# Cross-attention with routed experts on one core: the loads and steps ahead of the slot loop in another order

### What is the reference?

```python
# x (32, 100, 128), ctx_1024 (32, 1444, 128), 16 heads of 8
def xattn(query, ctx):                       # query = layernorm(x)
    q = (query @ Wq.T + bq);  k = (ctx @ Wk.T + bk);  v = (ctx @ Wv.T + bv)   # split into heads
    scores = einsum('bhtd,bhsd->bhts', q, k) / sqrt(8) + causal   # the mask leaves only the first 100 of the context
    attn = softmax(scores)
    return einsum('bhts,bhsd->bhtd', attn, v) @ Wo.T + bo
x = x + xattn(layernorm(x), ctx_1024)
z = layernorm(x) * ln_g + ln_b
probs = softmax(z @ rW + rb)                 # 8 experts, the best two of each token, weights renormalised
out = x + sum over the two experts of w_e * (gelu(z @ W1[e] + b1[e]) @ W2[e] + b2[e])
```

### Which lines change?

V's and O's weights and their biases are loaded by ScalarE's queue right behind K's, not by SyncE's behind the first loads of K and Q. The bias row is made right after the context's transposes. The first normalised x is made by ScalarE, not by VectorE. The first transposed x and the first Q use two banks of the sums instead of the spare bank. For every group SyncE waits for Q's written parts only ahead of the Q rows, not ahead of K's blocks, and the K rows are loaded ahead of Q's blocks. GpSimd builds the row of ones and the denominators' mask, and does the scalars of group 1, earlier.

```diff
--- before.py
+++ after.py
@@ -88,7 +88,8 @@
         return found
-    SPARES = [(-1, w, 0) for w in ("cT", "k", "k low", "xT", "q", "q low", "v")]
+    SPARES = [(-1, w, 0) for w in ("cT", "k", "xT", "k low", "q", "q low", "v")]
     TURNS = []
     for s in range(LAST_SLOT + 1):
@@ -285,6 +286,12 @@
         block = ctx.enter_context(nc.Block())
+        def spare_bank(what, g):
+            if g == 0 and what in ("xT", "q", "q low"):
+                return BANK_ND + int(what != "xT")
+            return BANK_SPARE
         y_back_rows = y_list.rearrange("(k t b) c -> k t b c", k=2, t=T)
         def load_back(eng, g, k):
@@ -336,27 +343,36 @@
                 sp.wait_ge(spare_emptied, spare_number("q low", g))
                 write_part(g, q_part, q_split, Q_PARTS, 1, q_written)
-            def load_pair(g, m, split_rows, rows, split_blk, blk, loaded):
-                sets = slice(PAIR * m, PAIR * m + PAIR)
+            def load_blocks(g, m, split, blk, loaded):
                 for j in range(HS):
-                    src = split_blk[g % 2].rearrange("(n j) r t -> j r n t", j=HS)[j][:, sets]
-                    sp.dma_start(blk[32 * j:32 * j + 32, sets, j].bitcast(F32), src).then_inc(loaded[m], 16)
-                src = split_rows[g % 2].rearrange("(n j) r t -> (j r) n t", j=HS)[:, sets]
-                sp.dma_start(rows[:, sets].bitcast(F32), src).then_inc(loaded[m], 16)
+                    src = split[g % 2].rearrange("(n j) r t -> j r n t", j=HS)[j][:, PAIR * m:PAIR * m + PAIR]
+                    sp.dma_start(blk[32 * j:32 * j + 32, PAIR * m:PAIR * m + PAIR, j].bitcast(F32), src
+                                 ).then_inc(loaded[m], 16)
+            def load_rows(g, m, split, rows, loaded):
+                src = split[g % 2].rearrange("(n j) r t -> (j r) n t", j=HS)[:, PAIR * m:PAIR * m + PAIR]
+                sp.dma_start(rows[:, PAIR * m:PAIR * m + PAIR].bitcast(F32), src).then_inc(loaded[m], 16)
             def load_scores_side(g, m):
                 wait(sp, scores_ready, (g - 1) * UNITS + BG * PAIR * (m + 1))
                 if g == 0:
                     sp.wait_ge(blk_zeroed, 2 * m + 1)
-                load_pair(g, m, q_split, q_rows, k_split, k_blk, s_loaded)
+                load_blocks(g, m, k_split, k_blk, s_loaded)
+                if m == 0:
+                    sp.wait_ge(q_written, (g + 1) * 16 * len(Q_PARTS))
+                load_rows(g, m, q_split, q_rows, s_loaded)
             def load_shifted_side(g, m):
                 wait(sp, st_ready, (g - 1) * UNITS + BG * PAIR * (m + 1))
+                load_rows(g, m, k_split, k_rows, t_loaded)
                 if g == 0:
                     sp.wait_ge(blk_zeroed, 2 * m + 2)
-                load_pair(g, m, k_split, k_rows, q_split, q_blk, t_loaded)
+                load_blocks(g, m, q_split, q_blk, t_loaded)
             load_x(0)
             sp.dma_start(wq_sb[:], wq_t).then_inc(wq_loaded, 16)
@@ -368,14 +384,8 @@
                 if g > 0:
                     load_shifted_side(g - 1, 1)
                 sp.wait_ge(k_written, (g + 1) * 16 * len(K_PARTS))
-                sp.wait_ge(q_written, (g + 1) * 16 * len(Q_PARTS))
                 load_scores_side(g, 0)
                 load_shifted_side(g, 0)
-                if g == 0:
-                    sp.dma_start(wv_sb[:], wv_t).then_inc(wo_loaded, 16)
-                    sp.dma_start(cols[:, 2:3], bv).then_inc(wo_loaded, 16)
-                    sp.dma_start(wo_sb[:], wo_t).then_inc(wo_loaded, 16)
-                    sp.dma_start(bo_sb[:], bo).then_inc(wo_loaded, 16)
                 if g + 2 < G:
                     load_x(g + 2)
                 load_scores_side(g, 1)
@@ -503,8 +513,12 @@
             def spare(what, g):
-                wait(pe, spare_emptied, spare_number(what, g) - 1)
-                dst = ps[:, BANK_SPARE]
+                if g == 0 and what in ("xT", "q", "v"):
+                    pe.wait_ge(spare_emptied, spare_number({"xT": "cT", "q": "xT", "v": "k low"}[what], 0))
+                else:
+                    wait(pe, spare_emptied, spare_number(what, g) - 1)
+                dst = ps[:, spare_bank(what, g)]
                 if what == "cT":
                     pe.wait_ge(c_loaded[g % 2], 16 * (g // 2 + 1))
                     for b in range(BG):
@@ -536,24 +550,24 @@
             pe.wait_ge(ident_built, 1)
             spare("cT", 0)
+            pe.wait_ge(wo_loaded, 64)
+            nc.tensor.matmul(ps[0:1, BANK_ND, 0:C], cols[:, 2:3], wo_sb[:], start=True, stop=True
+                             ).then_inc(ob_ps, 1)
             pe.wait_ge(wk_loaded, 32)
             spare("k", 0)
             pe.wait_ge(ident_built, 2)
-            spare("k low", 0)
-            spare("xT", 0)
-            pe.wait_ge(wq_scaled, 1)
-            spare("q", 0)
-            spare("q low", 0)
-            pe.wait_ge(masks_built, 1)
-            pe.wait_ge(maxima_zeroed, 1)
-            pe.wait_ge(wo_loaded, 64)
-            spare("v", 0)
-            pe.wait_ge(const_built, 1)
-            nc.tensor.matmul(ps[0:1, BANK_ND, 0:C], cols[:, 2:3], wo_sb[:], start=True, stop=True
-                             ).then_inc(ob_ps, 1)
             pe.wait_ge(ob_summed, 1)
             nc.tensor.matmul(ps[0:T, BANK_ND + 1, 0:C], ones_row[:], ob_row[:], start=True, stop=True
                              ).then_inc(ob_spread, 1)
+            spare("xT", 0)
+            spare("k low", 0)
+            pe.wait_ge(wq_scaled, 1)
+            pe.wait_ge(ob_ready, 1)
+            spare("q", 0)
+            spare("q low", 0)
+            spare("v", 0)
+            pe.wait_ge(masks_built, 1)
+            pe.wait_ge(maxima_zeroed, 1)
             for s in range(LAST_SLOT + 1):
                 if s < ALL:
                     scores(s)
@@ -568,7 +582,7 @@
                     if slot == s:
                         spare(what, of)
                 if s == PV_LAG:
-                    pe.wait_ge(ob_ready, 1)
+                    pe.wait_ge(spare_emptied, spare_number("v", 0))
                 if 0 <= s - PV_LAG < ALL:
                     weighted_values(s - PV_LAG)
@@ -619,11 +633,15 @@
             act.dma_start(cs[:, 0], ctx_1024[0:BG, 0:T, :].rearrange("b s c -> s b c")).then_inc(c_loaded[0], 16)
             act.dma_start(wk_sb[:], wk_t).then_inc(wk_loaded, 16)
             act.dma_start(cols[:, 1:2], bk).then_inc(wk_loaded, 16)
+            act.dma_start(wo_sb[:], wo_t).then_inc(wo_loaded, 16)
+            act.dma_start(cols[:, 2:3], bv).then_inc(wo_loaded, 16)
+            act.dma_start(bo_sb[:], bo).then_inc(wo_loaded, 16)
+            act.dma_start(wv_sb[:], wv_t).then_inc(wo_loaded, 16)
             def empty(what, g):
                 act.wait_ge(spare_filled, spare_number(what, g))
-                src = ps[:, BANK_SPARE]
+                src = ps[:, spare_bank(what, g)]
                 if what == "cT":
                     last = nc.scalar.copy(c_t[:], src[:, 0:NT])
                 elif what == "xT":
@@ -670,7 +688,7 @@
             def apply_first(g, half):
                 act.wait_ge(ln1_step, g * LN1_STEPS + LN1_STEPS)
-                wait(act, spare_filled, spare_number("xT", g - 1))
+                wait(act, spare_filled, spare_number("xT", g - 1) if g > 0 else 0)
                 for b in (2 * half, 2 * half + 1):
                     last = nc.scalar.activation(xn[:, b], x_all[:, BG * g + b], ACT.Identity,
                                                 bias=ln1[:, 3, b:b + 1], scale=ln1[:, 1, b:b + 1])
@@ -688,21 +706,23 @@
                     last.then_inc(zn_ready, 1)
             empty("cT", 0)
-            act.wait_ge(wk_loaded, 32)
-            empty("k", 0)
-            empty("k low", 0)
             act.wait_ge(wq_loaded, 32)
             nc.scalar.mul(wq_sb[:], wq_sb[:], QSCALE).then_inc(wq_scaled, 1)
             nc.scalar.mul(bqs[:], cols[:, 0:1], QSCALE).then_inc(bq_scaled, 1)
+            act.wait_ge(x_loaded[0], 16)
+            apply_first(0, 0)
+            apply_first(0, 1)
+            act.wait_ge(wk_loaded, 32)
+            empty("k", 0)
+            empty("xT", 0)
+            empty("k low", 0)
+            act.wait_ge(ob_spread, 1)
+            nc.scalar.copy(ob_sb[:], ps[0:T, BANK_ND + 1, 0:C]).then_inc(ob_ready, 1)
             act.wait_ge(bq_scaled, 1)
-            empty("xT", 0)
             empty("q", 0)
             empty("q low", 0)
             act.wait_ge(v_zeroed, 1)
             empty("v", 0)
-            act.wait_ge(ob_ps, 1)
-            act.wait_ge(ob_spread, 1)
-            nc.scalar.copy(ob_sb[:], ps[0:T, BANK_ND + 1, 0:C]).then_inc(ob_ready, 1)
             apply_first(1, 0)
             apply_first(1, 1)
             for s in range(LAST_SLOT + 1):
@@ -921,19 +941,14 @@
             first_stats(0)
             first_variances(0)
-            dve.wait_ge(ln1_step, LN1_STEPS)
-            for b in range(BG):
-                last = nc.vector.tensor_scalar(xn[:, b], x_all[:, b], ln_mv[:, 0, b, 0:1], ln1[:, 1, b:b + 1],
```

(16 more changed lines are left out.)

### What did one profiled run look like?

How to read it: one execution, slowest core, us unless ns; L and a number is a source line. 1 busy time by engine, 2 the same in 40 slices (tenths; PEclk the granted TensorE clock), 3 DMA queues, 4 the chain that set the end, 5 groups by cost and what they waited for, 6 DMA issues and landing times.

```text
span 428.4 us, 10022 instructions
## 1 busy us (share of the span) xinstructions
PE 303.0 (71%) x3288; PEld 215.3 (50%) x3288; DVE 250.4 (58%) x762; ACT 225.0 (53%) x527; POOL 220.3 (51%) x332
## 2 busy tenths in 40 slices
PE   3308999999999998999999893421079899983000
PEld 1105566666666666566666562421058788763000
DVE  3402465758788688696888974537425555542073
ACT  2104589789786885985976743120056556641000
POOL 7891010331234826818537376686607777777500
PEclk9999999999999999998999997555569999998555
DMA  3588779999795994975667210101123433431066
GB/s 89 153 207 193 200 192 236 250 245 296 183 283 133 220 290 119 266 217 142 195 168 194 79 27 16 28 22 34 37 65 102 108 109 96 113 92 37 9 250 201
DMA packets 61666, 63.16 MB, mean 147 GB/s; under 512 B 9792, under 2 KB 58436, under 8 KB 61616
## 3 DMA queue, kind: packets, MB, share of 16 engines
q1 hardware_dynamic: 53278, 53.11, 47.2%
q0 software_dynamic: 5120, 6.69, 5.2%
q10 hardware_dynamic: 3218, 2.73, 1.9%
HBM read 40.00 MB, written 23.40 MB: 148 GB/s over the span
## 4 chain that ended last, share of the span: by engine, by line
POOL 27%; PE 25%; issue 22%; DMA 13%; DVE 5%; SPq 4%; ACT 3%; POOLq 0%; DVEq 0%; ACTq 0%
POOL z_list L1206 14%; DMA z_in<-z_list 6%; PE ps L498 4%; PE ps L589 4%; PE ps L438 3%; PE ps L601 3%; DMA k_blk<-y_list 3%; POOL y_list L1251 2%; PE ps L479 2%; POOL ln L1173 2%; POOL ln L1181 2%; PE ps L482 2%; PE ps L581 1%; POOL x_all L1213 1%; DMA z_list<-rows_out,row_at 1%
## 5 line engine op out<-in xcount | busy, mean ns | idle before, releaser
L803 DVE TENSOR_REDUCE maxima<-ps 100x4 fp32r<-100x400 f32 x128 | 72.7, 568 | 49.9 <-PE ps L438 49.0
L660 ACT ACTIVATE probs<-ps 100x400 f32<-100x400 f32 x128 | 64.7, 505 | 40.9 <-PE ps L482 39.6
L1206 POOL DMA_INDIRECT z_list<-rows_out,row_at x64 | 64.9, 1013 | 20.3 <-issue 17.6
L654 ACT COPY ps<-causal 100x400 f32<-100x400 f32 x126 | 63.5, 504 | 4.2 <-DVE maxima L803 4.0
L438 PE MATMUL ps<-k_blk,q_rows 128*100 128x400 f32 x128 | 57.7, 451 | 4.2 <-ACT ps L654 4.1
L498 PE MATMUL ps<-probs,v_all 100*32 100x100 f32 x1024 | 49.5, 266 | 0.0
L1225 POOL TENSOR_TENSOR attn_t<-nd,r_den 128x200 f32<-128x200 f32 x16 | 9.8, 612 | 75.3 <-DVE r_den L821 75.3
L479 PE MATMUL ps<-shifts,picks 116*100 116x400 f32 x128 | 48.4, 378 | 0.0
L498 PE MATMUL ps<-probs,den_mask 100*32 100x100 f32 x1024 | 46.5, 254 | 0.0
L482 PE MATMUL ps<-q_blk,k_rows 128*100 128x400 f32 x128 | 45.1, 353 | 0.0
L737 ACT ACTIVATE z_cols<-ps,cols 128x256 f32<-128x256 f32 x32 | 18.1, 565 | 48.1 <-PE ps L581 48.1
(11 more groups left out here) (182 smaller groups left out, 553.1 us busy)
## 6 DMA issues: line engine op xcount, KB each, us to landing
k_split<-k_part SPq DMA_DIRECT2D x32, 200.0 KB, 4.4
q_split<-q_part SPq DMA_DIRECT2D x32, 200.0 KB, 3.4
k_blk<-k_split SPq DMA_DIRECT2D x64, 100.0 KB, 3.6
q_rows<-q_split SPq DMA_DIRECT2D x16, 400.0 KB, 4.9
q_blk<-q_split SPq DMA_DIRECT2D x64, 100.0 KB, 2.8
k_rows<-k_split SPq DMA_DIRECT2D x16, 400.0 KB, 5.1
z_in<-z_list SPq DMA_DIRECT2D x32, 132.0 KB, 2.3
x_all<-in_x SPq DMA_DIRECT2D x8, 200.0 KB
```

Of the source, the lines that this page charges most:

```text
L654: nc.scalar.copy(ps[0:T, BANK_S + s % 2, 0:NT], causal[:].bitcast(F32).rearrange("p j t -> p (j t)")).then_inc(bank_masked, 1)
L660: nc.scalar.activation(probs[:, s % 4].rearrange("p j t -> p (j t)"), ps[0:T, BANK_ST + s % 2, 0:NT], ACT.Exp).then_inc(exped, 1)
L803: nc.vector.tensor_reduce(maxima[:, N % 2, at:at + HS], ps[0:T, BANK_S + s % 2, 0:NT].rearrange("p (j t) -> p j t", j=HS), AX_X, ALU.max). ...
L1206: pool.indirect_dma_start(z_list, bass.IndirectOffsetOnAxis(row_at[:, BG * k + b:BG * k + b + 1], 0), rows_out[:, g % 2, k, b], None).then ...
```

### What were the times without the change?

| | |
|---|---|
| time before, median of three (lowest to highest) | 431.28 us (429.08 to 433.96) |
| profiled execution, own time | 430.35 us |
| its span | 428.4 us |
| PE busy | 303.0 us (71%) |
| DVE busy | 250.4 us (58%) |
| ACT busy | 225.0 us (53%) |
| POOL busy | 220.3 us (51%) |

### What was predicted before the run?

The prediction took the start-up chain before the slot loop as the bound: slots start 9 us earlier, late loads cost 1 to 1.5 us, net gain 7.8, so 431.3 - 7.8 = 423.5 us, 8 times in 10 between 420.5 and 427.

### What happened to the run time?

Run time went down by 1.1%.

| | before | after |
|---|---|---|
| median of 10 | 429.4 us (426.92 to 433.96) | 425.0 us (422.80 to 425.68) |
| profiled execution: its time / span | 430.35 / 428.4 us | 423.42 / 421.8 us |
| first score product (slot 0) starts | 36.54 us | 26.77 us |
| ratio after / before | | 0.9893 (95% interval 0.986 to 0.9925) |

The kernel is 1.1% faster, 4.6 us by the ratio (429.4 x 0.0107). The execution traced before took 0.95 us more than its median and the one traced after 1.6 us less, so the two traces end further apart than the medians. In the chain of waits of the changed kernel (start, length, what) the weights land at 9.06 us, the bias row's two short products (L554, L560) stand early in it and V's product not at all, and the Q rows are issued as soon as Q's parts are written. These lines answer to the earlier trace rows.

The account below looks back on a forecast made before the run.

Parts of the forecast that it names:

- faster by over 1%: Whole kernel: the outcome that the change gains more than 1%, given a chance of 0.87.
- The start: Before the slot loop: Q's parts near 16.5 us, writes landed near 22.2, Q rows about 27; slots start 9 us earlier.
- making xn (the normalised x) faster: Start-up on ScalarE: xn takes 1.65 us instead of 4.57, yet Q's parts come no earlier.
- The mechanism of what is given back: Slot loop: SyncE clears lists until about 38.3 us, group 1's K part is ready near 32, slots 14 and 16 wait.
- The step that failed: Slots 14 and 16: late loads cost 1 to 1.5 us of wait.
- a net of 7.8 us: Whole kernel: net gain of 7.8 us after what late loads give back.
- loads 5 to 6 us earlier: SyncE's later loads in the slot loop: they gain only some 5 to 6 us of the 9.
- 2 us to spare: Slots 14 and 16 before the change: SyncE's later loads had about 2 us to spare.
- the rest of the lead: From 51 us on TensorE is busy 173.6 of 184 us, so an earlier start should be kept unless loads run late.
- The base: Whole kernel before the change: 431.3 us, from which the gain of 7.8 us was subtracted.

### Why was the prediction right, and where its sum was off?

The prediction was 423.5 us with a range of 420.5 to 427 and 0.87 for faster by over 1%; 425.0 was measured, 4.6 us (3.2 to 6.0) less than before, by a ratio of 0.9893.

**The main cause.** The gain comes from loading V's and O's weights early, so that V's product and the bias row no longer stand between the weights' landing and the first slot. Before, SyncE issued the weights behind ten loads of K and Q; they landed at 32.29 us, V's product ran at 32.53, the bias row behind it, and the first score product started at 36.54. With only these loads moved to ScalarE's queue and the constants for the bias row and the denominators built early, it started at 29.01, and the kernel took 424.76 us, 0.9883 of before; the whole change gave 0.9893 and, in a second measurement, 0.987, which the intervals (some 0.5% to either side) can't tell from it. The loads alone gave only 0.9959: TensorE then waited 11.2 us for GpSimd's last constant. So the early constants have to come with the early loads. What the other parts of the change add to the time is within the noise: they started the slots 2.2 us earlier still.

**The start: right.** The prediction put the weights at 8.4 us, Q's first part at 16.5, its writes' landing at 22.2 and the first score product near 27, 9 us earlier. Measured: 9.06, 16.79, 22.6 and 26.77, 9.8 us earlier. In particular it was right that making xn (the normalised x) faster, 1.65 us instead of 4.57, brings no earlier Q: K's product now waits for the weights and started at 9.62 instead of 7.04, and K, the transposed x, K's low part, the bias copy and Q stand in one line behind it. With xn left on VectorE and only weights and constants moved, Q's first part came at 17.05, with the whole change at 16.79 and 17.03. By the Trainium skill ("DMA: Bandwidth & Descriptors", section "Issuing engines are not separate DMA queues") DMAs of different issuing engines run on the same 16 DMA engines and interleave, so that another issuer saves only the issuing time. Whether the weights' earlier loads delay the others is not shown here: VectorE could start on x at 4.82 us before and at 5.45 to 5.86 in six traces with the loads moved, but at 4.52 in the seventh, with the same four loads under way.

**The mechanism of what is given back: right.** It was said that SyncE, busy with clearing the lists to about 38.3 us, would send group 1's loads late, and that TensorE would wait at slots 14 and 16. SyncE was busy to 37.66, and that this came so near to 38.3 is partly luck: the stores began 1.5 us later, as forecast, and with their 5.50 us of before would have ended at 39.0, but took 4.13. Group 1's K part, ready from 31.0, was written from 37.70, and from one score product to the next slots 15 and 16 took 2.37 and 2.62 us instead of 1.2 (the wait forecast for slot 14 stands between the products of 14 and 15). With the lists cleared at 9.4 to 13.6 us both took 1.2 us and the kernel took 419.6 us, 0.9782 of before: the late clearing is what holds the early start back in the slots.

**The step that failed: its size, and a net of 7.8 us.** The sum had 1 to 1.5 us for late loads and nothing else. In one trace they cost 2.6 us, in another of the same kernel 1.1. Its terms were a start 9 us earlier, loads 5 to 6 us earlier and 2 us to spare. Measured, the start was 9.8 and 9.7 us earlier in the two traces. The Q rows that slot 16 needs were issued at 53.93 before and landed near 59.2, 1.7 us ahead of the product; in the changed kernel they landed near 53.7 and 52.0, so 5.5 and 7.2 us earlier. That leaves 2.6 and 0.8 us of wait: the landing of these loads differs more between executions than the sum allowed.

```profile
53.93 0.43 SPq L345 DMA_DIRECT2D q_rows<-q_split  x1
```

In the slots behind them nothing more was lost; in one trace 1.3 us even came back at slot 32, where the kernel before had a wait. But the sum also let the rest of the lead pass untouched to the end. From slot 120 to the end of the span it shrank from 8.6 to 6.6 us in one trace and from 9.1 to 6.9 in the other; the medians lie lower still, at 4.4 and 6.0 us. Of this tail about 0.8 us is one store of rows to the lists that took 3.22 instead of 2.43 us, and 0.4 us the last load back (12.32 against 11.89); the rest, some 0.7 us, lies mostly in the experts' tiles. The store in the chain of waits, before and after:

```profile
294.57 2.43 DMA z_list<-rows_out,row_at
```

```profile
286.00 3.22 DMA z_list<-rows_out,row_at
```

Why these were longer was not tested. With the lists cleared early the lead shrank too, from 10.6 to 9.3, so the place of the clearing isn't the cause; with only weights and constants moved the store took 2.43 us and the lead shrank by 0.5 us, from 6.3 to 5.8. Whether other parts of the change lengthen the tail stays open.

**The base.** The forecast subtracted from 431.3 us, the median of three executions. Over ten the kernel before has 429.4. The base was 1.9 us too high, and the gain, 7.8 us against 4.4 by the medians, 3.4 us too large. The two errors pull the predicted time in opposite directions, and so it missed by only 1.5: that nearness is luck, not the sum's accuracy.

**What executions differ by.** The traces have short falls of the granted clock in the slots, from 1.0 (2.4 GHz) to 0.5 (1.2 GHz), at places that differ: near 137 and 195 us before, 158 and 240 after, and 127, 158 and 240 in the changed kernel's second trace. Two of these recur, so not all of it is chance. One stands here, in the changed kernel (stretches of 2 us; columns as above, the clock third from the right):

```profile
236.00:238.00 2.00, 1.30 (x22) 0.79 (x21) 2.00 (x6) 1.84 (x4) 0.00 (x0) 1.00 0.00 0
238.00:240.00 2.00, 1.89 (x27) 1.19 (x26) 1.90 (x4) 1.06 (x3) 1.60 (x2) 1.00 0.00 0
240.00:242.00 2.00, 2.00 (x23) 1.21 (x23) 0.57 (x3) 1.02 (x3) 1.79 (x3) 0.59 0.04 8
242.00:244.00 2.00, 2.00 (x11) 1.93 (x10) 1.03 (x4) 0.00 (x0) 1.39 (x3) 0.56 0.10 27
```

Ahead of it TensorE had been busy for 1.30 and 1.89 of 2 us, with gaps. Slots 126 and 127 took 2.82 and 3.05 us here, 2.26 and 2.08 in the trace of before, where the clock held: 1.5 us. By the Trainium skill ("TensorE: Matmul & The Clock Gate", Part 1) the clock is a gate with these two levels that follows how busy TensorE has been; the levels agree. This fall cost the end nothing: GpSimd, whose work leads on to the end, began the store of rows above at 286.00 against 294.57, 8.57 us ahead, as it had been ahead of the fall (8.55 us, at 238.96 against 247.51).

### What carries over to other kernels?

An earlier start is worth only as much as the queue that feeds the loop can follow: before counting it, look at what the issuing engine has in program order between the first loads and the next group's, and when each piece was ready and when it was issued. Bulk work that nobody needs soon (here eight clearing stores, 4 to 6 us of SyncE) belongs into a quiet stretch ahead of the loop; moved back by one group it only delays the next group's loads. When loads are moved, look also for the next wait of the same instruction, here a constant that GpSimd built last, without which the moved loads gave 1.8 of some 5 us. One trace of a variant is one execution: compare its time with the median before reading its end.

### What did the runs show that was not expected?

TensorE's products at the start of the slots are slow although the granted clock is 1.00 in the rows. The changed kernel's score product at 28.23 takes 0.54 us and the one at 48.87 takes 0.42, with a clock of 1.00 in both stretches; the kernel before has the same step between 51.3 and 53.6 us. With the weight loads alone moved, the first products took 0.54, but from 38.94 on, only 5 us behind the first slot, nearly all took 0.43, and the lead grew by itself from 2.33 us at slot 0 to 5.24 at slot 14. So a lead of some 3 us can come or stay away in the start with no change in the work. What decides it was not tested.
